# Audio tower on one core: norm factors ahead in GpSimd's queue, parts of the row maxima as upper halves, causal mask of the natural scores added by VectorE

## The chip, the cores and the metric

One Trainium2 chip, of which the program uses one core. The metric is the device time of one execution in microseconds. The kernel before takes 606.0 us, the median of 3 runs (605.38 to 606.32).

## The reference, cut to what matters

The input is 32 rows of 256 time steps with 128 features. Three layers follow each other, each adding to its input except the first:

```
h = windows of 5 steps of x (256 -> 252 tokens), 640 features, @ W + b           # tokeniser
a = layernorm(h);  xn = layernorm(a) * gamma + beta                              # two norms in a row
q, k, v = split(xn @ w_qkv)              # 8 heads of 16
attn = softmax(where(causal, -inf, q @ k.T / 4));  h = h + (attn @ v) @ w_out + b_out + a
z = layernorm(h);  probs = softmax(z @ Wr + br);  e = argmax(probs);  G = max(probs)
h = h + G * (relu(z @ W1[e] + b1[e]) @ W2[e] + b2[e])                            # one expert of 8
```

## The kernel before, in words

Stage A handles the 32 rows of the batch one after another, 252 tokens each, kept as two halves of 126 tokens on the partitions. It is a pipeline written out by hand: each engine runs one `step(i)` for each i, and a step holds work of up to eight rows at once, each at another lag (`i.lag(d)` is row i - d). The first 10 steps and the last ones are unrolled, the rest is a loop over four steps. Every engine executes its queue strictly in order, and waits on semaphores for the others, so the order of the calls in the five `step` functions is the schedule. Stage B then reads the tokens back, sorted by expert, in 70 tiles.

What row i goes through in stage A, by lag:

- Lag 0: the tokeniser's matmuls (`conv`), VectorE's `tokens` and the mean and variance (`mv`); GpSimd's `norm_factors` (lines 480 to 495) makes the factors of the norm by a power of -0.5, `rstd`, 1.04 us on line 492; VectorE's `normalise` (line 806) waits for it, TensorE transposes and projects q and k (`z_transpose`, `project_qk`, line 1039), ScalarE's `qk_copy` (line 588) copies them. GpSimd's `add_bias` (line 502) prepares the residual.
- Lag 0 to 1: fp32 accuracy is kept in bf16 matmuls by splitting each value into three bf16 parts (`first_rest` on line 781, `second_parts` on line 597, `third_parts` on line 774), which go through HBM into the stacked tiles Q and K.
- Lag 2: the natural scores (`scores`, lines 1059 to 1064), queries on the partitions, only to find each query's maximum. A half-row of 126 queries takes 126 keys, the other 252: 378 columns (TRI) for a head in a PSUM bank. A third matmul (line 1063) adds a mask, 0 or -1e30, to the two diagonal blocks. VectorE's `row_max` (line 742) reduces the 3 x 126 columns to three negated maxima. After the eighth head `negate_max`, `max_part0`, `max_rest`, `max_part1` and `max_part2` (lines 750 to 768) join them to two and split them into three bf16 parts.
- Lag 3: TensorE's `max_transpose` (line 1100) and ScalarE's `nmaxT_copy` (line 608) bring these parts into rows 96 to 98 of Q.
- Lag 4: the transposed scores with the maximum already subtracted (`scores_T`), ScalarE's exp (`exp_scores`, line 568), GpSimd's `keep_causal` (line 477), which sets the entries above the diagonal to zero, and `values`.
- Lag 5: output projection, residual, mean and variance (`mv2`) on VectorE.
- Lag 6: GpSimd's `norm_factor2` (lines 511 to 516), ScalarE's `normalise2` (line 638), router logits and the choice of the expert.
- Lag 7: ranks, and GpSimd's `scatter` (line 527), two indirect DMAs that write the row's records into the expert's bin in HBM. It waits for `normalise2` of its row.

GpSimd's order in a step, for heads 0 to 7 of lag 4: mask 0, `norm_factor2` of lag 6, masks 1 and 2, `scatter` of lag 7 (first half), mask 3, `norm_factors` of lag 0, masks 4 and 5, `scatter` (second half), masks 6 and 7, `add_bias`. ScalarE's: exp 0, `second_parts`, exp 1, `nmaxT_copy`, `oT_copy`, exp 2, `normalise2` of lag 6, `v_copy`, exp 3, and so on to `zT_copy`, the residual's two instructions, `qk_copy` and exp 7.

## Time and profile before

| | |
|---|---|
| median of 3 runs | 606.0 us |
| the profiled execution | 606.83 us, its span 605.1 us |
| TensorE busy | 483.5 us, 80% |
| VectorE busy | 442.3 us, 73% |
| GpSimd busy | 392.3 us, 65% |
| ScalarE busy | 358.9 us, 59% |
| granted TensorE clock, mean | 0.918 |

Stage A fills the first 490 us or so of the span, stage B the last 100. The busy shares are means over both and over the time in which the pipeline fills and drains. How to read the rows further down: a timeline row gives the start, the duration, the engine, the line and the tiles (output, then inputs); an instruction can begin before the one ahead of it on its engine has ended, so the distance between two starts is what an instruction costs the queue. In a group of a line, the mean duration is followed by the idle time of the engine just before it and by what ended that idle time.

### The profile page before, as it was taken

Reading aid. Unit: us, or ns where it says so; the run is one execution under the profiler, and the core shown is the slowest. Engines: PE = TensorE matmul, PEld = TensorE weight load, DVE = VectorE, ACT = ScalarE, POOL = GpSimd, SP = SyncE. Lnnn points to the kernel's source line nnn. Section 1 sums busy time; section 2 is a strip of 40 time slices with the busy share of each in tenths; the row PEclk is TensorE's granted clock in tenths of the full one; section 3 lists DMA queues with packets and bytes.
Section 4 is the critical chain, followed back from the end, with each engine's and each line's share of the span. In section 5 each row is a group of like instructions: output and inputs, shape, how many; then the busy total and the mean of one; then the engine's idle time right before and its main releaser. Section 6 shows DMA issues by size and latency. Waiting matters only on the chain.

```text
span 605.1 us, 17544 instructions
## 1 busy us (share of the span) xinstructions
PE 483.5 (80%) x4393; PEld 400.7 (66%) x4393; DVE 442.3 (73%) x1685; ACT 358.9 (59%) x910; POOL 392.3 (65%) x766
## 2 busy tenths in 40 slices
PE   5788899898898899899889889999787517877660
PEld 4576787777777777777777777777564315666550
DVE  4666788888878888888887888888885444756650
ACT  1434677677676677667777677777766205544430
POOL 3213557776777776777777776677767423777774
PEclk9687999999999999999999999999999657877885
DMA  2333553533344433333344433333320035555530
GB/s 79 87 111 92 149 161 116 145 115 109 108 136 122 119 116 104 112 112 109 107 114 126 127 114 112 104 103 105 106 88 28 27 105 158 165 146 152 154 96 19
DMA packets 67456, 67.44 MB, mean 111 GB/s; under 512 B 35139, under 2 KB 58447, under 8 KB 67410
## 3 DMA queue, kind: packets, MB, share of 16 engines
q1 hardware_dynamic: 60498, 53.92, 32.0%
q0 software_dynamic: 6336, 12.47, 6.3%
q10 hardware_dynamic: 576, 0.53, 0.3%
q8 instruction: 19, 0.31, 0.2%
q14 instruction: 27, 0.22, 0.1%
HBM read 40.46 MB, written 26.48 MB: 111 GB/s over the span
## 4 chain that ended last, share of the span: by engine, by line
POOL 23%; issue 23%; PE 20%; DVE 12%; ACT 7%; DMA 7%; DVEq 2%; POOLq 2%; SPq 2%; ACTq 0%
PE ps L1039 6%; POOL rstd L492 5%; POOL rstd L514 4%; POOL P L477 4%; DMA out_dram<-y,tile_in 3%; ACT P L568 3%; PE ps L1019 3%; DVE z L806 2%; PE ps L1029 2%; DVEq L303 2%; PE ps L1127 2%; POOL base L502 2%; ACT qk L588 2%; POOL out_dram L553 2%; POOL bins L527 1%
## 5 line engine op out<-in xcount | busy, mean ns | idle before, releaser
L477 POOL TENSOR_SCALAR_AFFINE_SELECT P<-P 126x252 f32<-126x252 f32 x256 | 113.0, 453 | 80.8 <-ACT P L568 79.1
L742 DVE TENSOR_REDUCE nmax<-ps 126x3 f32<-126x378 f32 x256 | 137.7, 541 | 14.1 <-PE ps L1063 11.9
L568 ACT ACTIVATE P<-ps 126x378 f32<-126x378 f32 x256 | 121.0, 485 | 37.3 <-PE ps L1075 35.8
L553 POOL DMA_INDIRECT out_dram<-y,tile_in x70 | 69.9, 999 | 35.6 <-DVE y L982 18.0
L527 POOL DMA_INDIRECT bins<-rec,slot x64 | 69.3, 1082 | 29.9 <-issue 18.4
L1019 PE MATMUL ps<-tok_w_sb,xT 128*126 128x128 f32 x640 | 86.2, 285 | 1.4 <-DMA tok_b_sb<-in_L_tok_b_dram 1.4
L1019 PEld LDWEIGHTS ps<-tok_w_sb,xT 128*126 128x126 f32 x640 | 81.4, 202 | 2.0 <-DMA tok_b_sb<-in_L_tok_b_dram 1.8
L1073 PE MATMUL ps<-Q,K 99*126 99x252 bf16 x256 | 74.1, 290 | 0.6 <-ACT P L568 0.6
L1063 PE MATMUL ps<-causal,ident_bf 126*126 126x252 bf16 x256 | 70.5, 275 | 0.0
L1061 PE MATMUL ps<-K,Q 96*126 96x252 bf16 x256 | 70.3, 275 | 0.0
L1059 PE MATMUL ps<-K,Q 96*126 96x126 bf16 x256 | 58.2, 227 | 3.1 <-DMA K<-splits 1.6
L1075 PE MATMUL ps<-Q,K 99*126 99x126 bf16 x256 | 55.7, 218 | 0.0
L806 DVE TENSOR_SCALAR z<-h,mv,rstd 126x128 f32<-126x128 f32 x64 | 25.3, 405 | 41.4 <-POOL rstd L492 41.3
L1230 PE MATMUL ps<-tT,expert 128*128 128x128 f32 x140 | 37.9, 359 | 21.7 <-DVE expert L968 21.7
L1230 PEld LDWEIGHTS ps<-tT,expert 128*128 128x128 f32 x140 | 26.1, 232 | 29.5 <-DVE expert L968 26.0
L697 ACT ACTIVATE hidT<-ps,expert 128x128 f32<-128x128 f32 x70 | 25.8, 368 | 33.1 <-PE ps L1230 30.3
L968 DVE COPY expert<-experts 128x385 f32 x70 | 25.4, 367 | 26.0 <-issue 26.0
L1073 PEld LDWEIGHTS ps<-Q,K 99*126 99x126 bf16 x256 | 34.9, 136 | 14.2 <-issue 12.4
L1086 PE MATMUL ps<-P,V 126*32 126x252 f32 x512 | 42.7, 390 | 0.5 <-POOL P L477 0.4
L1059 PEld LDWEIGHTS ps<-K,Q 96*126 96x126 bf16 x256 | 34.7, 136 | 6.9 <-DMA K<-splits 3.0
L1075 PEld LDWEIGHTS ps<-Q,K 99*126 99x126 bf16 x256 | 35.2, 138 | 2.1
L514 POOL TENSOR_TENSOR rstd<-var_e,neg_half 126x2 f32<-126x2 f32 x32 | 34.2, 1069 | 2.7
(167 smaller groups left out, 1278.5 us busy)
## 6 DMA issues: line engine op xcount, KB each, us to landing
splits<-parts SPq DMA_DIRECT2D x96, 126.0 KB, 2.3
Q<-splits SPq DMA_DIRECT2D x96, 126.0 KB
K<-splits SPq DMA_DIRECT2D x96, 126.0 KB
tile_in<-bins SPq DMA_DIRECT2D x70, 129.0 KB, 2.1
xt<-in_x_dram SPq DMA_DIRECT2D x32, 128.0 KB, 2.5
out_dram<-y,tile_in POOLq DMA_INDIRECT x70, 2.2
experts<-in_L_ffn_W_dram SPq DMA_DIRECT2D x2, 512.0 KB
bins<-rec,slot POOLq DMA_INDIRECT x64, 3.3
```

The costliest lines, as they stand in the source:

```text
L477: g.affine_select(out=diag, in_=diag, compare_op=ALU.is_ge, fill=0.0, base=0, pattern=[[0, 2], [1, HALF]], channel_multiplier=-1).then_inc ...
L527: g.indirect_dma_start(bins, bass.IndirectOffsetOnAxis(ap=slot[0:HALF, c, n:n + 1], axis=0), rec[0:HALF, c, n, :], None, bounds_check=E * ...
L553: g.indirect_dma_start(out.rearrange("b t u -> (b t) u"), bass.IndirectOffsetOnAxis(ap=tile_in[:, t.r % RING, IDCOL:REC].bitcast(I32), axi ...
L568: a.activation(P[0:HALF, hd, :], ps[0:HALF, TRN + hd % 2, 0:TRI], ACT.Exp).then_inc(exp_sb, 1)
L742: v.tensor_reduce(nmax3[0:HALF, b.r % 2, hd, :], ps[0:HALF, NAT + hd % 2, 0:TRI].rearrange("p (c s) -> p c s", c=3), AX.X, ALU.max, negate ...
L1019: last = mm(ps[0:HALF, M1, n * D:(n + 1) * D], xT[:, b.r % 2, n * HALF + k:(n + 1) * HALF + k], tok_w_sb[:, k, :], start=(k == 0), stop=(k ...
L1059: mm(ps[0:HALF, bank, 0:HALF], Q[0:ROWS, c, hd, 0:HALF], K[0:ROWS, c, hd, 0:HALF], start=True, stop=False, skip_group_check=True)
L1061: mm(ps[0:HALF, bank, HALF:TRI], Q[0:ROWS, c, hd, HALF:T], K[0:ROWS, c, hd, :], start=False, stop=False, skip_group_check=True)
L1063: mm(bass_diag(ps[0:HALF, bank, 0:TRI]), ident_bf[0:HALF, 0:HALF], causal[0:HALF], start=False, stop=True, skip_group_check=True).then_inc ...
L1073: mm(ps[0:HALF, bank, 0:T], K[0:MROWS, c, hd, 0:HALF], Q[0:MROWS, c, hd, :], start=True, stop=True, skip_group_check=True)
L1075: mm(ps[0:HALF, bank, T:TRI], K[0:MROWS, c, hd, HALF:T], Q[0:MROWS, c, hd, HALF:T], start=False, stop=True, skip_group_check=True).then_in ...
L1230: mm(ps[:, 2 + c, 0:128], expert[:, b.r % 4, 0:D], tT[:, c, :], start=True, stop=True).then_inc(hid_ps, 1)
```

## The change

It has three parts.

GpSimd's step runs `norm_factors` and then the first `scatter` after mask 3 (before: `scatter` after mask 2, `norm_factors` after mask 3). `norm_factor2` moves from behind mask 0 of the next step (lag 6) to the end of the step (lag 5), behind `add_bias`. On ScalarE `normalise2` moves from behind exp 2 to behind exp 1, so ahead of `nmaxT_copy`, `oT_copy` and exp 2.

The mask matmul of the natural scores is dropped. `row_max` is instead two `tensor_tensor_reduce` instructions: each adds the fp32 mask tile to a block of scores, writes the sum to a scratch tile `masked` and the maximum to one column of `rowmax`. The first takes the 126 columns of the first half, the second the 252 of the other.

The maxima are negated by one instruction. Their bf16 parts are no longer rounded and stored as bf16: a part is the upper 16 bits of the fp32 value (`upper`, a strided view), and the rest is the fp32 value less that. TensorE transposes the strided views. The six instructions on VectorE's queue after the last head (two in `negate_max`, then `max_part0`, `max_rest`, `max_part1`, `max_part2`) become three, all placed ahead of `first_rest`.

```diff
--- before.py
+++ after.py
@@ -91,7 +91,7 @@
         o_bias = sb("o_bias", [128, 2, D])
         ident = sb("ident", [128, 128])
         ident_bf = sb("ident_bf", [128, 128], BF16)
-        causal = sb("causal", [128, 2, HALF], BF16)
+        causal = sb("causal", [128, T])
         before = sb("before", [128, HALF], BF16)
         ones_bf = sb("ones_bf", [128, HALF], BF16)
         one_col = sb("one_col", [128, 1])
@@ -127,10 +127,9 @@
         Q = sb("Q", [128, 4, HEADS, T], BF16)
         K = sb("K", [128, 4, HEADS, T], BF16)
         V = sb("V", [128, 4, 2, HEADS, 32])
-        nmax3 = sb("nmax3", [128, 2, HEADS, 3])
-        nmax = sb("nmax", [128, 2, HEADS])
-        nmax_rest = sb("nmax_rest", [128, 2, HEADS])
-        nmax_parts = sb("nmax_parts", [128, 2, 2, PARTS, HEADS], BF16)
+        rowmax = sb("rowmax", [128, 2, 2, HEADS])
+        masked = sb("masked", [128, 2, TRI])
+        nmax = sb("nmax", [128, 2, 2, PARTS, HEADS])
         nmaxT = sb("nmaxT", [PARTS * HEADS, 2, T], BF16)
         P = sb("P", [128, HEADS, TRI])
         oT = sb("oT", [128, 2, T])
@@ -204,7 +203,7 @@
         third_out = [sem(f"third_out{n}") for n in range(2)]
         stack_in = [sem(f"stack_in{n}") for n in range(2)]
         nat_ps, max_sb = sem("nat_ps"), sem("max_sb")
-        nm_sb, nmp1, nmr1, nmp2, nmp3 = (sem(n) for n in ("nm_sb", "nmp1", "nmr1", "nmp2", "nmp3"))
+        nm_sb, nmp2, nmp3 = (sem(n) for n in ("nm_sb", "nmp2", "nmp3"))
         nmT_ps, nmT_sb = sem("nmT_ps"), sem("nmT_sb")
         max_in = [sem(f"max_in{n}") for n in range(2)]
         trn_ps, exp_sb, sel_sb, av_ps = sem("trn_ps"), sem("exp_sb"), sem("sel_sb"), sem("av_ps")
@@ -277,6 +276,10 @@
 
             return parts[:, c, 2 - n:4 + n:1 + 2 * n, :]
 
+        def upper(a):
+
+            return a.bitcast(BF16)[..., 1::2]
+
         def bass_diag(a):
 
             return bass.AP(a.tensor, a.offset, [list(a.ap[0]), [T, 2], [1, HALF]])
@@ -443,14 +446,14 @@
             link(g.affine_select(out=ident[:], in_=ident[:], compare_op=ALU.is_equal, fill=0.0, base=0,
                                  pattern=[[-1, 128]], channel_multiplier=1))
             g.tensor_copy(ident_bf[:], ident[:]).then_inc(s_ident, 1)
-            g.memset(causal[:], 0.0)
+            link(g.memset(causal[:], 0.0))
             g.memset(ones_bf[:], 1.0)
             g.memset(neg_half[:], -0.5)
             g.memset(one_e[:], 1.0)
             link(g.memset(before[:], 1.0))
 
-            link(g.affine_select(out=causal[:], in_=causal[:], compare_op=ALU.is_ge, fill=NEG, base=0,
-                            pattern=[[0, 2], [-1, HALF]], channel_multiplier=1))
+            link(g.affine_select(out=causal[:, HALF:T], in_=causal[:, HALF:T], compare_op=ALU.is_ge, fill=NEG, base=0,
+                            pattern=[[-1, HALF]], channel_multiplier=1))
 
             link(g.affine_select(out=before[:], in_=before[:], compare_op=ALU.is_gt, fill=0.0, base=0,
                             pattern=[[1, HALF]], channel_multiplier=-1))
@@ -529,20 +532,22 @@
                                      oob_is_err=False).then_inc(scattered[b.r % 4], 16)
 
             def step(i):
-                b, r, q = i.lag(4), i.lag(6), i.lag(7)
+                b, u, q = i.lag(4), i.lag(5), i.lag(7)
                 for hd in range(HEADS):
                     if b.live():
                         keep_causal(b, hd)
-                    if hd == 0 and r.live():
-                        norm_factor2(r)
-                    if hd == 2 and q.live():
-                        scatter(q, 0)
-                    if hd == 3 and i.live():
-                        norm_factors(i)
+                    if hd == 3:
+                        if i.live():
+                            norm_factors(i)
+                        if q.live():
+                            scatter(q, 0)
                     if hd == 5 and q.live():
                         scatter(q, 1)
-                    if hd == 7 and i.live():
-                        add_bias(i)
+                    if hd == 7:
+                        if i.live():
+                            add_bias(i)
+                        if u.live():
+                            norm_factor2(u)
 
             pipeline(pool, step)
 
@@ -670,7 +675,7 @@
                         exp_scores(b, hd)
                     if hd == 0 and i.lag(1).live():
                         second_parts(i.lag(1))
-                    if hd == 2 and r.live():
+                    if hd == 1 and r.live():
                         normalise2(r)
                     if hd == 6:
                         if i.live():
@@ -739,33 +744,30 @@
             def row_max(b, hd):
 
                 wait(dve, nat_ps, b, per=HEADS, upto=hd + 1)
-                v.tensor_reduce(nmax3[0:HALF, b.r % 2, hd, :],
-                                ps[0:HALF, NAT + hd % 2, 0:TRI].rearrange("p (c s) -> p c s", c=3),
-                                AX.X, ALU.max, negate=True).then_inc(max_sb, 1)
-
+                wait(dve, max_sb, b, per=HEADS, upto=hd - 1)
+                wait_apart(dve)
+                v.tensor_tensor_reduce(masked[0:HALF, hd % 2, 0:HALF], ps[0:HALF, NAT + hd % 2, 0:HALF], causal[0:HALF, HALF:T],
+                                       1.0, NEG, ALU.add, ALU.max, rowmax[0:HALF, b.r % 2, 0, hd:hd + 1])
+                v.tensor_tensor_reduce(masked[0:HALF, hd % 2, HALF:TRI], ps[0:HALF, NAT + hd % 2, HALF:TRI], causal[0:HALF],
+                                       1.0, NEG, ALU.add, ALU.max, rowmax[0:HALF, b.r % 2, 1, hd:hd + 1]).then_inc(max_sb, 1)
 
             def negate_max(b):
                 c = b.r % 2
                 wait(dve, max_sb, b, per=HEADS)
-                v.tensor_copy(nmax[0:HALF, 0, :], nmax3[0:HALF, c, :, 0])
-                v.tensor_tensor(nmax[0:HALF, 1, :], nmax3[0:HALF, c, :, 1], nmax3[0:HALF, c, :, 2], ALU.min).then_inc(nm_sb, 1)
-
-            def max_part0(b):
+                wait(dve, nmT_ps, b.lag(2))
+                wait_apart(dve)
+                v.tensor_scalar(nmax[0:HALF, c, :, 0, :], rowmax[0:HALF, c], -1.0, None, ALU.mult).then_inc(nm_sb, 1)
+
+            def max_part1(b):
+                c = b.r % 2
                 wait(dve, nm_sb, b)
-                wait(dve, nmT_ps, b.lag(2))
-                v.tensor_copy(nmax_parts[0:HALF, b.r % 2, :, 0, :], nmax[0:HALF]).then_inc(nmp1, 1)
-
-            def max_rest(b):
-                wait(dve, nmp1, b)
-                v.tensor_tensor(nmax_rest[0:HALF], nmax[0:HALF], nmax_parts[0:HALF, b.r % 2, :, 0, :], ALU.subtract).then_inc(nmr1, 1)
-
-            def max_part1(b):
-                wait(dve, nmr1, b)
-                v.tensor_copy(nmax_parts[0:HALF, b.r % 2, :, 1, :], nmax_rest[0:HALF]).then_inc(nmp2, 1)
+                v.tensor_tensor(nmax[0:HALF, c, :, 1, :], nmax[0:HALF, c, :, 0, :], upper(nmax[0:HALF, c, :, 0, :]),
+                                ALU.subtract).then_inc(nmp2, 1)
 
             def max_part2(b):
+                c = b.r % 2
                 wait(dve, nmp2, b)
-                v.tensor_tensor(nmax_parts[0:HALF, b.r % 2, :, 2, :], nmax_rest[0:HALF], nmax_parts[0:HALF, b.r % 2, :, 1, :],
+                v.tensor_tensor(nmax[0:HALF, c, :, 2, :], nmax[0:HALF, c, :, 1, :], upper(nmax[0:HALF, c, :, 1, :]),
                                 ALU.subtract).then_inc(nmp3, 1)
 
             def third_parts(b):
@@ -924,9 +926,8 @@
                     v.memset(K[ROWS:MROWS, 2 * i.n:2 * i.n + 2], 1.0).then_inc(s_fill, 1)
                 turn((row_max, n, 5), (hits, r), (record_id, r))
                 turn((first_hit, r), (row_max, n, 6), (one_expert, r), (exp_sum, r))
-                turn((residual, u), (row_max, n, 7), (residual_stats, u), (negate_max, n), (residual_moments, u), (max_part0, n),
-                     (record_gate, r), (max_rest, n), (first_rest, i), (max_part1, n))
-                turn((max_part2, n))
+                turn((residual, u), (row_max, n, 7), (residual_stats, u), (negate_max, n), (residual_moments, u), (max_part1, n),
+                     (record_gate, r), (max_part2, n), (first_rest, i))
 
             pipeline(dve, step)
 
@@ -1058,9 +1059,7 @@
                 wait(pe, max_sb, b, per=HEADS, upto=hd - 1)
                 mm(ps[0:HALF, bank, 0:HALF], Q[0:ROWS, c, hd, 0:HALF], K[0:ROWS, c, hd, 0:HALF], start=True, stop=False,
                    skip_group_check=True)
-                mm(ps[0:HALF, bank, HALF:TRI], Q[0:ROWS, c, hd, HALF:T], K[0:ROWS, c, hd, :], start=False, stop=False,
-                   skip_group_check=True)
-                mm(bass_diag(ps[0:HALF, bank, 0:TRI]), ident_bf[0:HALF, 0:HALF], causal[0:HALF], start=False, stop=True,
+                mm(ps[0:HALF, bank, HALF:TRI], Q[0:ROWS, c, hd, HALF:T], K[0:ROWS, c, hd, :], start=False, stop=True,
                    skip_group_check=True).then_inc(nat_ps, 1)
 
             def scores_T(b, hd):
@@ -1098,7 +1097,7 @@
                 wait(pe, nmT_sb, b.lag(1))
                 for n in range(2):
                     last = tp(ps[0:PARTS * HEADS, MID, n * HALF // 2:(n + 1) * HALF // 2].bitcast(BF16),
-                              nmax_parts[0:HALF, b.r % 2, n].rearrange("p s h -> p (s h)"), ident_bf[0:HALF, 0:HALF])
+                              upper(nmax[0:HALF, b.r % 2, n].rearrange("p s h -> p (s h)")), ident_bf[0:HALF, 0:HALF])
                 last.then_inc(nmT_ps, 1)
 
             def heads_transpose(b):
```

## Rows read from the trace of the kernel before

**Rows 1.** Busy by stretch: us, busy us (count) of PE, PEld, DVE, ACT, POOL; clock, DMA, GB/s.

```profile
194.56:359.50 164.94, 148.41 (x1519) 124.63 (x1521) 139.22 (x540) 117.57 (x290) 121.89 (x253) 1.00 0.39 114
```

**Rows 2.** Chain of waits, 190 to 280 us: start, us, engine, output, line.

```profile
208.55 1.05 POOL rstd L492
...
211.41 1.13 PE ps L1039 x4
...
222.16 1.05 POOL rstd L492
```

**Rows 3.** GpSimd's timeline, two stretches: start, us, engine, line, operation, tiles.

```profile
120.63 0.72 POOL L514 TENSOR_TENSOR rstd<-var_e,neg_half 126x2 f32<-126x2 f32 x1
...
214.59 0.91 POOL L477 TENSOR_SCALAR_AFFINE_SELECT P<-P 126x252 f32<-126x252 f32 x1 [2.11 <-ACT P L568]
215.47 0.72 POOL L502 TENSOR_TENSOR base<-base_h,o_bias 126x256 f32 x1
216.15 0.40 POOL L477 TENSOR_SCALAR_AFFINE_SELECT P<-P 126x252 f32<-126x252 f32 x1
216.52 0.18 POOL L511 TENSOR_SCALAR neg_m<-mv 126x2 f32<-126x2 f32 x1
...
217.05 1.18 POOL L514 TENSOR_TENSOR rstd<-var_e,neg_half 126x2 f32<-126x2 f32 x1
...
219.77 1.08 POOL L527 DMA_INDIRECT bins<-rec,slot  x1 [0.53 <-issue]
220.87 0.42 POOL L477 TENSOR_SCALAR_AFFINE_SELECT P<-P 126x252 f32<-126x252 f32 x1
221.37 0.19 POOL L487 TENSOR_SCALAR var_e<-mv 126x2 f32<-126x2 f32 x1
```

**Rows 4.** ScalarE's timeline, 213 to 228 us.

```profile
216.59 0.36 ACT L608 COPY nmaxT<-ps 24x252 bf16<-24x252 bf16 x1 [0.33 <-PE ps L1100]
217.28 0.58 ACT L613 COPY oT<-ps 128x504 f32<-128x504 f32 x1 [0.33 <-PE ps L1089]
217.76 0.49 ACT L568 ACTIVATE P<-ps 126x378 f32<-126x378 f32 x1
218.53 0.88 ACT L638 ACTIVATE rec<-rec,neg_mz,rstd 126x128 f32<-126x128 f32 x2 [0.28 <-POOL neg_mz L516]
219.32 0.35 ACT L602 COPY V<-ps 126x256 f32<-126x256 f32 x1
219.57 0.48 ACT L568 ACTIVATE P<-ps 126x378 f32<-126x378 f32 x1
```

**Rows 5.** VectorE's timeline, 213 to 228 us.

```profile
214.56 0.68 DVE L781 TENSOR_TENSOR rest<-qk,parts 128x504 f32<-128x504 f32 x1
...
216.96 0.68 DVE L774 TENSOR_TENSOR parts<-rest,parts 128x504 bf16<-128x504 f32 x1
...
217.64 0.54 DVE L742 TENSOR_REDUCE nmax<-ps 126x3 f32<-126x378 f32 x1
218.09 0.16 DVE L903 CAST slot<-slot_f 126x2 int32<-126x2 f32 x1
218.16 0.42 DVE L786 TENSOR_TENSOR h<-ps,tok_b_sb 126x256 f32<-126x256 f32 x1
```

**Rows 6.** VectorE's groups by line in that stretch: xcount | busy us, mean ns | idle.

```profile
L806 DVE TENSOR_SCALAR z<-h,mv,rstd 126x128 f32<-126x128 f32 x24 | 10.0, 420 | 16.1 <-POOL rstd L492 16.1
...
L768 DVE TENSOR_TENSOR nmax_parts<-nmax_rest,nmax_parts 126x16 bf16<-126x16 f32 x12 | 8.0, 663 | 0.4
...
L764 DVE CAST nmax_parts<-nmax_rest 126x16 bf16<-126x16 f32 x12 | 4.5, 375 | 0.0
...
L844 DVE TENSOR_TENSOR lg<-ps,b_r_sb 126x16 f32<-126x16 f32 x12 | 2.1, 175 | 5.0 <-PE ps L1146 5.0
```

**Rows 7.** TensorE's timeline, 200 to 213.5 us.

```profile
208.19 0.27 PE L1063 MATMUL ps<-causal,ident_bf 126*126 126x252 bf16 x1
208.30 0.38 PE L1121 MATMUL ps<-ident,cn 126*128 126x126 f32 x2
```

## The prediction

> **What bounds the kernel now.** I read four views, in this order. First the busy time by stretch for twelve rows in the middle of stage A [rows 1]: all five engines are busy between 71% and 90% of the stretch, at full clock, and no engine is full. 164.94 us over 12 rows of the batch (each line's x12 in [rows 6]) is 13.75 us a row. TensorE carries 148.41 / 12 = 12.37 us of it and VectorE 139.22 / 12 = 11.60 us; ScalarE and GpSimd about 10 us. So what sets 13.75 us is a loop of waits between engines, and the chain of waits names it [rows 2]: from one `rstd` of line 492 to the next it is 222.16 - 208.55 = 13.61 us (every fourth row takes some 0.4 us more at the loop's turn, hence 13.75).
>
> The loop, read from GpSimd's and ScalarE's own timelines [rows 3, 4]: `rstd` starts at 208.55; VectorE normalises, TensorE transposes and projects q and k (1.13 us in [rows 2]), ScalarE copies them, then runs the exp of head 7, GpSimd masks head 7 and ends `add_bias` at 215.47 + 0.72 = 216.19. That is 7.64 us, call it part one. Part two: GpSimd masks head 0, runs `norm_factor2`, masks heads 1 and 2, waits for ScalarE's `normalise2` and issues `scatter` (1.08 us), masks head 3, and starts `norm_factors` at 221.37: 5.18 us. Then 0.79 us to the next `rstd`. Sum 13.61. VectorE's row of line 806 confirms it: it sat idle 16.1 us over 12 rows for that `rstd`, 1.34 us a row [rows 6], so VectorE is a follower with about that much room.
>
> **GpSimd's and ScalarE's new order.** `norm_factors` no longer stands behind `scatter`, and `norm_factor2` comes ahead of the mask of head 0. GpSimd's side of part two loses 0.37 us (mask of head 0, 216.15 to 216.52) and 1.10 us (scatter, 219.77 to 220.87), and the wait for `normalise2`. But the mask of head 3 still stands ahead of `norm_factors`, it needs the exp of head 3, and `normalise2` moves on ScalarE from behind the exp of head 2 to behind the exp of head 1. So the maxima's copy, the copy of `oT` and the exp of head 2, which ran while GpSimd worked on `norm_factor2`, now queue behind it. Part two becomes, in start-to-start times of [rows 3, 4]: `norm_factor2` and the hand-over to ScalarE, 216.52 to 218.53, 2.01; `normalise2` 0.79; maxima's copy 0.28 (0.36 less the overlap of 0.08 to 0.10 that its neighbours show); `oT` 0.48; exp of head 2 0.41; V's copy 0.25; exp of head 3 whole 0.48; mask of head 3 with its gaps 0.54. Sum 5.24 us, against 5.18. As the edit stands it replaces a GpSimd queue by a ScalarE queue of the same length.
>
> The gain must come from collisions. The `rstd` of line 514 takes 1.18 us where VectorE's `third_parts` (line 774, 216.96 to 217.64) starts just before it, and 0.72 in a row where they are apart [rows 3, 5]. VectorE gets later by its wider row maxima (below) and `norm_factor2` earlier by 0.37 us, so I expect this pair to miss each other mostly: -0.46. In part one the mask of head 7 is stretched too, from 0.40 to 0.91 us, by VectorE's `first_rest` (line 781, 214.56 to 215.24) [rows 3, 5]; `first_rest` now comes three wider maxima later and can fall on the mask, on `add_bias` or behind both: between -0.5 and 0. The loop's bounds are so 13.61 - 0.38 - 0.50 = 12.7 and 13.61 + 0.06 = 13.7. I take the line 514 pair gone and the other kept: 13.61 + 0.06 - 0.46 = 13.2 us. `scatter` itself now stands behind `norm_factors`, some 1.9 us later. Behind it is the mask of head 4, which nothing needs until the second half of the values; its transfer is awaited only by line 825, four rows on.
>
> **The mask on VectorE.** Removed: one reduce over 378 elements a head. Start to start it takes 217.64 to 218.09, 0.45 us, not its 0.54 of duration [rows 5]: the next instruction begins some 0.09 before the end. Added: two instructions with one PSUM and one SBUF input, over 126 and 252 elements. The nearest row has the same kinds of input: line 786, 256 elements, 0.42 us [rows 5]; with line 844 (16 elements, 0.175 us, [rows 6]) a straight line gives 0.29 and 0.41 us, or 0.20 and 0.33 start to start. Neither showed a stall from GpSimd, so I count none. Each also writes a second result, the maximum; how, no row here shows. From below that is free: 0.53 us a head. From above each of the two maxima is a small instruction and nothing overlaps: 0.29 + 0.41 + 2 x 0.16 = 1.02 us. I take two small instructions that follow on as line 903 does, 0.07 us each (218.09 to 218.16, [rows 5]), as most of VectorE's small work there does: 0.67 us a head, +0.22, 8 times that +1.7 us a row of the batch.
>
> The Trainium skill, page "VectorE: DVE Perf Modes", section "Two Vector instructions with no wait between them", says that an operation which also writes out its accumulator is two instructions; its rules for authors add that the number of VectorE operations is what costs, not semaphores. No run here shows it. By it there are four instructions a head where one stood, which speaks for the costlier half of the range.
>
> **The maxima's parts.** Removed: lines 750, 751, 756, 760, some 0.1 us each by their neighbours' pace, and lines 764 and 768, 0.38 and 0.66 us long because they wait while GpSimd works [rows 6]; together 0.4 + 1.0 = 1.4 us. Added: three small ones, ahead of `first_rest`, 0.35 us. If they too must wait for GpSimd they cost up to 0.9. Net -1.05, bounds -1.05 and -0.5. The waits that `row_max` and `negate_max` gain are for VectorE's own work two heads back and for a transpose two rows back, both long done, so nothing queues behind them. The parts are ready about a microsecond earlier, so TensorE's `max_transpose` and ScalarE's copy don't wait; both are off the loop.
>
> VectorE's sum: 11.60 + 1.7 - 1.05 = 12.25 us, plus 0.3 us of short waits that stay (logits 5.0 / 12 = 0.4 in [rows 6], shrinking). 12.55 us is below 13.2: its wait for `rstd` shrinks from 1.34 to some 0.6 us, and hides the wider maxima. If that cover is gone they cost in full. Bounds: 0.53 us a head gives 11.4; 1.02 gives 11.6 + 4.6 - 1.05 + 0.3 = 15.4.
>
> **The mask off TensorE.** The matmul of line 1063 takes the queue 0.11 us (208.19 to 208.30, [rows 7]), not its modelled 0.27: 8 x 0.11 = 0.9 us a row, from 12.37 to 11.5. It is not on the loop (the q and k projection is), so it gives nothing directly, but without it TensorE's 12.4 would be the next bound at once.
>
> **Sum.** The loop is closed in 24 intervals (all lags live from row 7 to 31). 24 x (13.2 - 13.6) = -10 us, and -1 for the fewer waits while the pipeline fills and drains. The mask tile made once in fp32 instead of bf16 lies ahead of the first row, where GpSimd waits for data anyway: nothing. The profiled execution took 606.8 (span 605.1 and 1.7 around it), 0.8 above the median: 596 against it, 595 against the median of 606.0.
>
> **Rivals.**
> - VectorE becomes the bound (slower). Place: the 16 new instructions a row. It decides from the point where 11.6 + 8 (p - 0.45) - 1.05 + 0.3 passes 13.75, so at p = 0.81 us a head, against my 0.67. For it: the second result is unseen in the trace, and VectorE already is 84% busy. Against: small operations follow each other at 0.07 to 0.08 us everywhere. At p = 0.91 the row takes 14.5 us: +0.8 x 24 = +19, 625 us; at the upper bound 15.4, +40, 646.
> - Loop exchanged, not shortened (same). `normalise2` ahead of four ScalarE instructions costs the 1.5 us that `scatter` and the mask of head 0 gave, and the collisions stay as they are: 13.61 + 0.06, nothing won. For it: my own sum of 5.24 against 5.18. Against: both stretched durations depend on an alignment that the new order changes. 606 us.
> - All collisions vanish and VectorE keeps up (much faster): 12.7 us a row by the loop, VectorE at 12.55 just below. -0.95 x 24 and the edges, -26: 580 us. Against: `first_rest` has to miss two GpSimd instructions in a row.
> - A lower TensorE clock, as it idles more: the stretch was at 1.00 with TensorE 90% busy [rows 1]; at 84% it may or may not stay. I give it no chance of its own.
>
> **Chances.** Forecast 0.48 (own range 587 to 602), VectorE bound 0.28, exchanged 0.14, much faster 0.10. Range 580 to 624: it takes in the fast end and VectorE's bound up to p = 0.90. A measurement here can tell about 0.2%, 1.2 us. Faster: 0.48 + 0.10 + a third of the exchanged case = 0.62; same 0.07; slower 0.31.
>
> **What would show it.** Right: rows from `rstd` to `rstd` of line 492 some 13.2 us apart; line 514 near 0.72 us; VectorE's wait at `normalise` down to about 0.6 us but not gone; no `scatter` on the chain between the mask of head 3 and `norm_factors`; ScalarE's `normalise2`, the `oT` copy and two exps on the chain in its place; the head's maxima 0.67 us start to start. Wrong: a chain that runs along VectorE's row maxima with no idle time before `normalise`; a small instruction of 0.15 us or more after each new one; the clock row below 1.00 in stage A; line 514 still at 1.18.

## The result, and the profile after

The changed kernel takes 617.04 us (median of 4 runs, 615.32 to 620.55) against 605.69 us before: a ratio of 1.0196, 95% interval [1.0144, 1.0248]. It is slower, by 1.4 to 2.5%. The forecast was 595 us and faster; 617 lies inside its range of 580 to 624, on the other side of no change, and only because the range had been widened for a VectorE that became the bound. That did not happen, so the range held by luck. The profiled execution took 615.7 us (span 613.9), 8.9 more than the one before.

First the busy time by stretch, for the same stretch as [rows 1]. The second row is a turn of VectorE's loop; the last four are 3 us windows around two places where TensorE had gaps (columns: stretch, length, busy us of PE, PEld, DVE, ACT and POOL with their counts, granted clock, DMA share, GB/s).

```profile
194.56:359.50 164.94, 142.03 (x1386) 117.61 (x1385) 135.38 (x781) 111.45 (x285) 116.81 (x249) 0.97 0.38 112
177.61:192.37 14.76, 12.41 (x125) 10.18 (x123) 10.69 (x64) 9.89 (x26) 9.63 (x22) 1.00 0.38 107
340.00:343.00 3.00, 1.79 (x13) 1.43 (x14) 2.21 (x13) 2.53 (x8) 1.26 (x5) 0.96 0.04 9
343.00:346.00 3.00, 3.00 (x23) 2.22 (x26) 2.17 (x14) 1.23 (x3) 2.12 (x5) 0.50 0.68 191
...
352.00:355.00 3.00, 1.40 (x23) 0.85 (x21) 0.63 (x5) 1.92 (x6) 2.34 (x7) 1.00 0.16 48
...
358.00:361.00 3.00, 3.00 (x17) 2.75 (x16) 2.32 (x14) 1.13 (x3) 1.94 (x6) 0.50 0.42 120
```

Every engine is less busy than in [rows 1], VectorE too (135.4 against 139.2 us, though with 781 instructions instead of 540). A part of that is only that the stretch now holds 11.8 rows of the batch instead of 12; over the 24 rows VectorE's work went from 278.5 to 274.4 us. TensorE has 6.4 us less, without the mask's matmuls. Nothing became full; the time went into waits. An ordinary row of the batch is a little shorter than in [rows 2]: 205.83 to 219.22, 13.39 us. GpSimd's timeline shows what it is made of:

```profile
212.10 1.24 POOL L505 TENSOR_TENSOR base<-base_h,o_bias 126x256 f32 x1
213.32 0.18 POOL L514 TENSOR_SCALAR neg_m<-mv 126x2 f32<-126x2 f32 x1
...
213.84 1.03 POOL L517 TENSOR_TENSOR rstd<-var_e,neg_half 126x2 f32<-126x2 f32 x1
...
215.12 0.76 POOL L480 TENSOR_SCALAR_AFFINE_SELECT P<-P 126x252 f32<-126x252 f32 x2
217.32 0.40 POOL L480 TENSOR_SCALAR_AFFINE_SELECT P<-P 126x252 f32<-126x252 f32 x1 [1.44 <-ACT P L573]
217.95 0.40 POOL L480 TENSOR_SCALAR_AFFINE_SELECT P<-P 126x252 f32<-126x252 f32 x1 [0.23 <-ACT P L573]
218.44 0.19 POOL L490 TENSOR_SCALAR var_e<-mv 126x2 f32<-126x2 f32 x1
...
219.22 1.01 POOL L495 TENSOR_TENSOR rstd<-var_e,neg_half 126x4 f32<-126x4 f32 x1
```

From the end of `base` (213.34) to the norm factors (218.44) is 5.10 us, where [rows 3] had 5.18. `scatter` is gone from this stretch, and 1.44 + 0.23 us of idle time stand in its place: GpSimd has masked heads 0 and 1 and waits for the exps of heads 2 and 3. ScalarE's timeline shows why they are late; both halves of `normalise2` (L643), the maxima's copy and the copy of `oT` come first:

```profile
215.18 0.88 ACT L643 ACTIVATE rec<-rec,neg_mz,rstd 126x128 f32<-126x128 f32 x2 [1.39 <-POOL neg_mz L519]
215.96 0.34 ACT L613 COPY nmaxT<-ps 24x252 bf16<-24x252 bf16 x1
216.21 0.56 ACT L618 COPY oT<-ps 128x504 f32<-128x504 f32 x1
216.68 0.47 ACT L573 ACTIVATE P<-ps 126x378 f32<-126x378 f32 x1
217.06 0.34 ACT L607 COPY V<-ps 126x256 f32<-126x256 f32 x1
217.31 0.47 ACT L573 ACTIVATE P<-ps 126x378 f32<-126x378 f32 x1
```

ScalarE itself stood idle for 1.39 us ahead of `rec`, for GpSimd's `neg_mz`, with copies and an exp queued behind it that [rows 4] had run in that time. The profile's groups give the sums over the kernel (after the bar: busy us, mean ns, then idle time and its releaser):

```profile
L751 DVE CUSTOM_DVE_ANT_0 masked<-ps,causal 126x252 f32<-126x252 f32 x256 | 106.0, 414 | 0.2 <-issue 0.2
L749 DVE CUSTOM_DVE_ANT_0 masked<-ps,causal 126x126 f32<-126x126 f32 x256 | 72.7, 284 | 43.4 <-PE ps L1062 29.4
...
L643 ACT ACTIVATE rec<-rec,neg_mz,rstd 126x128 f32<-126x128 f32 x64 | 28.1, 486 | 44.3 <-POOL neg_mz L519 44.3
...
L1110 PE MATMUL ps<-ident,oT 128*126 128x128 f32 x128 | 22.7, 304 | 31.7 <-ACT oT L618 31.7
```

The same two groups in the kernel before, where `rec` waited 10.4 us and TensorE's transpose of `oT` 1.2 us:

```profile
L638 ACT ACTIVATE rec<-rec,neg_mz,rstd 126x128 f32<-126x128 f32 x64 | 28.1, 487 | 10.4 <-POOL neg_mz L516 10.4
...
L1111 PE MATMUL ps<-ident,oT 128*126 128x128 f32 x128 | 19.5, 274 | 1.2 <-ACT oT L613 1.2
```

VectorE's timeline shows the new maxima and, in its first line, something that stage A of the trace of before has nowhere: 2.69 us in which VectorE waits for nothing that the profile shows.

```profile
187.23 0.29 DVE L749 CUSTOM_DVE_ANT_0 masked<-ps,causal 126x126 f32<-126x126 f32 x1 [2.69 <-issue]
...
204.22 0.29 DVE L749 CUSTOM_DVE_ANT_0 masked<-ps,causal 126x126 f32<-126x126 f32 x1
204.44 0.08 DVE L749 DVE_READ_ACCUMULATOR2_ANT rowmax<- 126x1 f32 x1
204.44 0.42 DVE L751 CUSTOM_DVE_ANT_0 masked<-ps,causal 126x252 f32<-126x252 f32 x1
204.78 0.08 DVE L751 DVE_READ_ACCUMULATOR2_ANT rowmax<- 126x1 f32 x1
204.78 0.25 DVE L815 RECIPROCAL rsum<-ps 126x16 f32<-126x16 f32 x1
```

Such a stand-still of 2.6 to 2.9 us comes at each of the four turns of the loop, every fourth row; VectorE's waits for `issue` at this line sum up to (us, times, longest; the fifth, 0.8 us, is elsewhere):

```profile
DVE masked L749 <- issue: 11.7, 5, 2.9
```

It reaches the row through the mean and variance `mv`, which VectorE makes late. GpSimd's timeline, behind the stand-still at 187.23:

```profile
191.59 0.19 POOL L490 TENSOR_SCALAR var_e<-mv 126x2 f32<-126x2 f32 x1 [1.30 <-DVE mv L801]
```

The instruction queue of the DMA moved 51 packets where it had moved 27 (packets, MB, share):

```profile
q14 instruction: 51, 0.42, 0.3%
```

**Where the 8.9 us come from**, by starts of `rstd` (L492 before, L495 after):

| stretch | before | after | difference |
|---|---|---|---|
| until row 7's `rstd` | 98.42 | 96.84 | -1.6 |
| 24 rows | 328.7 | 333.3 | +4.6 |
| last `rstd` to last `bins` scatter (the drain) | 64.9 | 71.5 | +6.6 |
| from there to the end | 113.0 | 112.3 | -0.7 |

In the middle, 18 rows of 13.5 on average gained 4.3 us together. Three turns of about 14.8 (13.99 before) lost 3.5 us, and three further rows in which the granted clock fell to 0.50 for a while lost 5.5: 16.30 and 15.55 (343.20 to 375.05; the fourth turn lies in the first of them) and the last row, 14.66. In the drain the rows of `norm_factor2` became longer: starts of its `rstd` from 435.59 to 482.18 over five rows before (46.6 us), from 438.63 to 491.74 after (53.1).

### The profile page after: what moved, and what is told of

It reads as the page before. It is cut to its first block, busy times and chain, and to the rows that moved or that the text cites. A ratio compares the mean times of both kernels' runs of the same rounds, so it can differ in the third digit from the quotient of the medians.

```text
span 613.9 us, 17982 instructions
## 1 busy us (share of the span) xinstructions
PE 470.2 (77%) x4137; PEld 384.8 (63%) x4137; DVE 439.1 (72%) x2357; ACT 348.0 (57%) x910; POOL 388.4 (63%) x766
## 4 chain that ended last, share of the span: by engine, by line
PE 29%; issue 19%; POOL 18%; DVE 11%; ACT 10%; DMA 5%; DVEq 3%; SPq 2%; POOLq 1%; ACTq 1%
PE ps L1040 5%; POOL base L505 4%; POOL rstd L517 4%; DMA out_dram<-y,tile_in 3%; PE ps L1110 3%; PE ps L1085 3%; PE ps L1145 3%; ACT oT L618 2%; PE ps L1072 2%; ACT P L573 2%; DVEq L306 2%; PE ps L1137 2%; POOL out_dram L558 2%; PE ps L1126 2%; POOL P L480 2%
## 5 line engine op out<-in xcount | busy, mean ns | idle before, releaser
L480 POOL TENSOR_SCALAR_AFFINE_SELECT P<-P 126x252 f32<-126x252 f32 x256 | 101.8, 410 | 84.4 <-ACT P L573 81.0
L751 DVE CUSTOM_DVE_ANT_0 masked<-ps,causal 126x252 f32<-126x252 f32 x256 | 106.0, 414 | 0.2 <-issue 0.2
L749 DVE CUSTOM_DVE_ANT_0 masked<-ps,causal 126x126 f32<-126x126 f32 x256 | 72.7, 284 | 43.4 <-PE ps L1062 29.4
L530 POOL DMA_INDIRECT bins<-rec,slot x64 | 67.2, 1050 | 32.9 <-issue 24.6
L1060 PE MATMUL ps<-K,Q 96*126 96x126 bf16 x256 | 60.1, 235 | 22.0 <-DVE rowmax L751 13.7
L1062 PE MATMUL ps<-K,Q 96*126 96x252 bf16 x256 | 71.8, 281 | 0.0
L643 ACT ACTIVATE rec<-rec,neg_mz,rstd 126x128 f32<-126x128 f32 x64 | 28.1, 486 | 44.3 <-POOL neg_mz L519 44.3
L1110 PE MATMUL ps<-ident,oT 128*126 128x128 f32 x128 | 22.7, 304 | 31.7 <-ACT oT L618 31.7
L1072 PEld LDWEIGHTS ps<-Q,K 99*126 99x126 bf16 x256 | 35.9, 140 | 14.8 <-issue 12.4
L1085 PE MATMUL ps<-P,V 126*32 126x252 f32 x512 | 44.3, 404 | 0.4 <-POOL P L480 0.3
L505 POOL TENSOR_TENSOR base<-base_h,o_bias 126x256 f32 (+1 forms) x32 | 33.6, 1050 | 8.2 <-ACT base_h L636 8.2
```

Of the source, the lines that this page charges most:

```text
L480: g.affine_select(out=diag, in_=diag, compare_op=ALU.is_ge, fill=0.0, base=0, pattern=[[0, 2], [1, HALF]], channel_multiplier=-1).then_inc ...
L530: g.indirect_dma_start(bins, bass.IndirectOffsetOnAxis(ap=slot[0:HALF, c, n:n + 1], axis=0), rec[0:HALF, c, n, :], None, bounds_check=E * ...
L749: v.tensor_tensor_reduce(masked[0:HALF, hd % 2, 0:HALF], ps[0:HALF, NAT + hd % 2, 0:HALF], causal[0:HALF, HALF:T], 1.0, NEG, ALU.add, ALU. ...
L751: v.tensor_tensor_reduce(masked[0:HALF, hd % 2, HALF:TRI], ps[0:HALF, NAT + hd % 2, HALF:TRI], causal[0:HALF], 1.0, NEG, ALU.add, ALU.max, ...
L1060: mm(ps[0:HALF, bank, 0:HALF], Q[0:ROWS, c, hd, 0:HALF], K[0:ROWS, c, hd, 0:HALF], start=True, stop=False, skip_group_check=True)
L1062: mm(ps[0:HALF, bank, HALF:TRI], Q[0:ROWS, c, hd, HALF:T], K[0:ROWS, c, hd, :], start=False, stop=True, skip_group_check=True).then_inc(na ...
```

## The experiments

**One edit of the order at a time.** GpSimd's order and ScalarE's `normalise2` can be moved apart, on the kernel before and on the changed one. e1 takes both, e5 only GpSimd's, e13 only ScalarE's; e2 takes only ScalarE's back from the change:

```diff
# e1: step() of GpSimd as in the change, and on ScalarE
-                    if hd == 2 and r.live():
+                    if hd == 1 and r.live():
                         normalise2(r)
# e5: step() of GpSimd as in the change, hd == 2 kept
# e13: hd == 1 alone, step() of GpSimd as before
# e2: the changed kernel with hd == 2; e11: with hd == 3 (and written out)
# e3: the changed kernel with both orders as before
```

> The kernel before with the new order of GpSimd's and ScalarE's queues alone; mask and maxima as before. Theory A (the loss has two causes: VectorE stands still 2.7 us at each turn of its loop, and normalise2 ahead of the oT copy lengthens the drain and the rows): no stand-still at the turn, rows between turns 13.3 to 13.7 us apart, the drain from the last norm factors to the last scatter some 68 us instead of 63: 606 to 612 us. Rival B (the reorder is good, the whole loss is VectorE's turn): 598 to 602 us.

Measured: 604.57 us, ratio 0.9968 [0.9955, 0.9981], between the two ranges. Rows of 13.3 to 13.6 (13.44 on average), no longer at the turn; the drain 69.3 us (64.9 before).

> The mask on VectorE and the upper halves alone, with the old order on GpSimd and ScalarE. Theory A: VectorE still stands still at the turn (5 times 2 to 3 us, of which some 1.0 to 1.4 us reach the time), rows between turns about 13.6 us: 608 to 613 us. Rival C (the wider maxima cost nothing, even at the turn): 604 to 607 us.

Measured: 616.54 us, 1.0162 [1.0143, 1.018]. Above the 608 to 613 us expected. Rows of 13.66 as before, but turns of 15.5 us, VectorE with 11.1 us of issue stand-still, the clock 0.97 over the loop, drain 63.1 us. The row behind a turn takes 13.86 us where the clock stayed at 1.00 and 14.9 to 15.3 behind the three turns where it fell. So the new order is not alone to blame: mask and upper halves in the old order lose 10 us at and behind the turns.

> The changed kernel with normalise2 back behind the exp of head 2; all else as changed. Theory A: the drain gets back to about 63 us and TensorE's wait for the oT copy (31.7 us in total) falls below 5: 606 to 611 us, the turns still cost 1 us more than before. Rival B: no difference from the changed kernel, 615 to 619 us, since the turn is what costs.

Measured: 590.46 us, 0.9753 [0.9687, 0.9819]. Some 15 us below the range expected. Rows of 12.3 to 12.8, TensorE's wait for `oT` 1.1 us over the kernel instead of 31.7, drain 63.8, turns still 14.7 to 15.0. One line of ScalarE's order is worth 26.6 us between this kernel and the changed one.

> The kernel before with GpSimd's new order alone; ScalarE's normalise2 stays behind the exp of head 2. Theory A (the place of normalise2 on ScalarE decides, both in the rows and in the drain): part two of the loop falls to norm_factor2 2.0, normalise2 0.8, V's copy 0.25, exp 0.5, mask 0.5 = 4.1 us instead of 5.2, so rows 12.5 us apart if TensorE's 12.4 us of work allow it, 12.6 to 12.9 rather; drain 64 us; no stand-still at the turn: 578 to 590 us. Rival E (without the mask moved off it, TensorE holds the rows at 13.3 us): 596 to 602 us.

Measured: 585.84 us, 0.9661 [0.9637, 0.9684]; rows of 12.8, turns 13.0, drain 65.6. GpSimd's order alone, on the kernel before, wins 21 us.

> The kernel before with one edit: ScalarE's normalise2 behind the exp of head 1 instead of head 2; GpSimd's order is the old one. If ScalarE's queue is what counts, part two of the loop (base ended to the norm_factors' start) becomes mask 0 0.37 + norm_factor2 and hand-over 2.01 + normalise2 0.79 + maxima 0.28 + oT 0.48 + exp 2 0.49 + mask 2 0.45 + scatter 1.3 + mask 3 0.5 = some 6.7 us instead of 5.2: rows of about 15 us and a time of 640 to 650 us. Rival: the rec that comes earlier frees scatter earlier and hides the delay of exp 2: rows of 13.6 us, 604 to 610 us.

Measured: 664.04 us, 1.0949 [1.0909, 1.0989], above even the 640 to 650 us of a ScalarE queue that counts in full. Rows of 15.62, where the clock fell and where it stayed at 1.00 alike; drain 71.8; the rival that hides the delay is out. GpSimd's timeline of it shows the price: the mask of head 1 (first line) still starts at once, the mask of head 2 waits 1.79 us for the exp that now stands behind `rec`, and the scatter and the norm factors stand behind that mask. (The idle time ahead of the scatter is no part of the price: [rows 3] has 0.53 us there.)

```profile
237.75 0.41 POOL L477 TENSOR_SCALAR_AFFINE_SELECT P<-P 126x252 f32<-126x252 f32 x1
239.95 0.41 POOL L477 TENSOR_SCALAR_AFFINE_SELECT P<-P 126x252 f32<-126x252 f32 x1 [1.79 <-ACT P L568]
241.05 1.08 POOL L527 DMA_INDIRECT bins<-rec,slot  x1 [0.69 <-ACT P L568]
```

From `base`'s end (235.46) to the norm factors is 7.19 us, where 6.7 had been worked out and [rows 3] has 5.18. So the early `normalise2` costs some 2 us a row where GpSimd's order is the old one (e13 against before). Where it is the new one it costs 0.6 us with the mask on TensorE (e1 against e5: 13.44 and 12.86) and 1.0 us with the mask on VectorE. In the drain it costs 4 to 8 us. The early `normalise2` is a loss by itself, and in e1 it ate nearly all that GpSimd's order gives.

> Changed kernel, VectorE written out, normalise2 one place further back, behind the exp of head 3. Theory A says that the place decides by what stands behind it: GpSimd's mask of head 3 and with it norm_factors no longer wait for it, but z3's transposition on TensorE and all behind it do. If the norm factors' loop is what is left: rows below 12.3 us, 566 to 572. If VectorE's and TensorE's own work (12.3 and 11.5 us a row) is what is left: 572 to 576, and more where TensorE waits for z3: 576 to 582.

Measured: 577.18 us, 0.9508 [0.9477, 0.954]: a head later still is not better than behind exp 2 (e6 below, 573.48). TensorE now waits 27.6 us over the kernel for `rec`, which had been named as the price.

**The stand-still at the turn.** VectorE's loop is written for four rows; the change makes its body longer. `wait_apart` adds a semaphore increment that nothing waits for, so the body of the kernel before can be made longer with no work in it; and the loop can be written out. Counts are of the built program's instructions on VectorE in the body of the loop: 279 before, 273 in e7, 397 in the changed kernel (its 64 accumulator reads come on top).

```diff
# e8, e9, e14, e15: the kernel before, N = 6, 3, 4, 5 (bodies of 471, 375, 407, 439)
             wait(dve, nat_ps, b, per=HEADS, upto=hd + 1)
+            for n in range(N):
+                wait_apart(dve)
             v.tensor_reduce(...
# e4: the changed kernel, e6: e2's kernel, e12: the kernel before, each with VectorE's stage A
# written out: for i in range(NB + LAST): step(Row(0, i)), no loop
-            pipeline(dve, step)
+            pipeline(dve, step, straight=True)
# e10: e6 with all five engines written out
```

> The kernel before with six semaphore increments of VectorE ahead of each head's reduce: no data work, but its loop body has 470 instructions, as many as the changed kernel's with its accumulator reads. Theory A' (the stand-still at the turn comes from the length of VectorE's loop body alone): idle time for issue of 2 to 3 us at each of five turns, and rows of 15 us there. Rival F (it comes from the new instruction's kind): no stand-still, though the fillers may make every row somewhat longer.

> The kernel before with three semaphore increments of VectorE ahead of each head's reduce instead of six: its loop body has 374 built instructions (before 278, changed 397). Theory A' (the length of the body makes the stand-still): an idle time for issue of 1.5 to 3 us once at each turn, shorter than the 3.4 of six, and rows between turns nearer to 13.7 than six's 14.7: 612 to 630 us. Rival F (six increments slowed VectorE so much that the turn only showed it): no idle time above 0.5 us at the turn, and the rows there no longer than the others by more than before's 0.4.

> The kernel before with 4 semaphore increments of no use after each row maximum on VectorE (loop body of 407 built instructions). Theory of loop-body length: at 375 the turn of the loop costs VectorE 0.6 us and at 471 3.4 us; if the cost begins below 407 the turns show an issue stand-still of 1 to 3 us and rows of 14.5 to 16 us at the turn, if not they stay within 0.6 us of the other rows. Rival: the stand-still comes from something else than length, then neither this run nor the next shows one. The fillers themselves slow each row to 13.8 to 14.1 us, as the 3 increments did.

> The same with 5 increments (loop body of 439 built instructions, close to the changed kernel's 461). Theory of loop-body length: a stand-still of 2 to 3 us at each turn in VectorE, rows of 16 to 17 us there against some 14.2 in the others. Rival: no stand-still, turns within 0.6 us of the other rows.

| kernel | body | time, ratio | stand-still at a turn | ordinary row, turn | instruction packets |
|---|---|---|---|---|---|
| before | 279 | 605.7 | none | 13.6, 14.0 | 27 |
| e9 | 375 | 611.89, 1.0097 [1.0065, 1.0129] | 0.5 | 13.7 to 14.1, 14.1 | 30 |
| e14 | 407 | 635.75, 1.05 [1.0475, 1.0524] | 3.2 to 3.5 | 14.1 to 14.4, 17.0 to 17.3 | 51 |
| e15 | 439 | 644.42, 1.0643 [1.0622, 1.0664] | 3.3 to 3.5 | 14.3 to 14.6, 17.1 to 17.4 | 52 |
| e8 | 471 | 653.32, 1.0773 [1.0714, 1.0832] | 3.4 | 14.75, 17.5 to 17.7 | 58 |

The lines at a turn, from VectorE's timelines of e9 and of e14:

```profile
192.29 0.55 DVE L744 TENSOR_REDUCE nmax<-ps 126x3 f32<-126x378 f32 x1 [0.54 <-issue]
```

```profile
199.12 0.55 DVE L744 TENSOR_REDUCE nmax<-ps 126x3 f32<-126x378 f32 x1 [3.24 <-issue]
```

The stand-still appears with length alone, between 375 and 407 instructions of this kernel's kinds, and hardly grows after that. The expectations had it grow: 1.5 to 3 us were expected of e9, which shows 0.5, and at most 3 us of e14 and e15, which show up to 3.5. The increments also made each row longer, and the granted clock fell at each turn of e8, e14 and e15, so the stand-still itself is read here, and not the time of the kernel.

> The changed kernel with all 39 steps of stage A written out on VectorE alone, so no loop and no turn there; the other four engines keep their loops. Theory A: the 2.7 us stand-stills vanish, every fifth row is 1.0 to 1.4 us shorter, and the clock doesn't dip in mid stage A: 617 - 5 to 12 = 605 to 612 us. Rival D (VectorE's instruction stream is fetched at a limited rate whatever its form, and the turn only shows it): the stand-still is spread over the rows and the time stays 615 to 620.

Measured: 613.03 us, 1.0115 [1.0057, 1.0173], just above the range expected. VectorE's issue time fell from 11.7 to 3.2 us (0.7 at most), but only 4 us of time came back, which is less than the spread of e4's runs (609 to 617): this kernel's loop has other long rows.

> The kernel before with VectorE's stage A written out, nothing else. Theory A: its short body paid nothing at the turn, so 604 to 607 us, as before. Rival G (written-out code is faster by itself, for its waits are for constants and need no register arithmetic): 595 to 602 us.

Measured: 604.62 us, 0.9977 [0.995, 1.0005]: where there is no stand-still, writing out gives nothing.

> The changed kernel with normalise2 behind the exp of head 2 and stage A written out on VectorE alone. Theory A: the turn's 2.4 us of lost time go, five times, but rows of straight code also paid now and then (four rows of 14.7 us in the changed kernel written out so): 590 - 4 to 10 = 580 to 586 us. Rival D (the fetch is a matter of rate): 589 to 592.

Measured: 573.48 us, 0.9477 [0.9436, 0.9518], the fastest of all, and 6.5 us below the range expected. Rows of 12.3 to 12.9 with no long turn, 12.49 on average over the 24 rows where e2 has 13.01. GpSimd's timeline, and ScalarE's, of the same row (lines stand a few further down than in the changed kernel: L484 for L480, L521 for L517, L647 for L643):

```profile
216.92 1.03 POOL L521 TENSOR_TENSOR rstd<-var_e,neg_half 126x2 f32<-126x2 f32 x1
...
218.20 1.12 POOL L484 TENSOR_SCALAR_AFFINE_SELECT P<-P 126x252 f32<-126x252 f32 x3
219.94 0.41 POOL L484 TENSOR_SCALAR_AFFINE_SELECT P<-P 126x252 f32<-126x252 f32 x1 [0.62 <-ACT P L577]
220.43 0.19 POOL L494 TENSOR_SCALAR var_e<-mv 126x2 f32<-126x2 f32 x1
```

```profile
217.28 0.58 ACT L622 COPY oT<-ps 128x504 f32<-128x504 f32 x1 [0.18 <-PE ps L1092]
217.76 0.49 ACT L577 ACTIVATE P<-ps 126x378 f32<-126x378 f32 x1
218.25 0.88 ACT L647 ACTIVATE rec<-rec,neg_mz,rstd 126x128 f32<-126x128 f32 x2
219.04 0.35 ACT L611 COPY V<-ps 126x256 f32<-126x256 f32 x1
219.29 0.48 ACT L577 ACTIVATE P<-ps 126x378 f32<-126x378 f32 x1
```

`oT` and exp 2 run while GpSimd works on `norm_factor2`, `rec` starts with no wait, three masks follow each other, and only exp 3 is waited for. `base`'s end (216.42) to the norm factors is 4.01 us instead of 5.10: the 1.0 us of a row.

> As the changed kernel with normalise2 behind the exp of head 2, but stage A written out on all five engines. Theory A: only VectorE paid at the turn, so the others' loops cost little: 571 to 575 us, within 0.5% of the version with VectorE alone written out (573.5). Rival D (instruction fetch of all engines together becomes the limit): 578 us or more, with idle time for issue on TensorE.

Measured: 574.12 us, 0.9435 [0.9372, 0.9498], the same within its interval: only VectorE's turn costs.

**The parts of the maxima.** e7 is e5 with the upper halves as the maxima's parts, the mask still a matmul and one reduce a head:

> The kernel before with GpSimd's new order and the upper halves, normalise2 behind the exp of head 2, and the mask still a matmul on TensorE with one reduce a head on VectorE: VectorE's loop body stays short (272 built instructions, before 278, changed 397). Theory A: rows 12.4 to 12.9 us, no stand-still at the turn: 576 to 588 us, the fastest of all. Rival E: TensorE's queue bounds the rows at 13.2 us or more: 594 to 600.

Measured: 580.17 us, 0.9554 [0.9525, 0.9584]; rows of 12.7, turns no longer. Against e5 the parts give 5.7 us, and against e7 the mask on VectorE, written out (e6), 6.7 more. With the loop left rolled (e2) the mask loses 10.3.

**Why e4 is not at e1's 604.6.** Both have the new order and no stand-still of 1 us or more, and differ in mask and maxima; e4 has rows of 13.4 too, but three of 14.6 to 15.0, which are some 4 us of the 8, and its drain is 2.3 us longer. In windows of 3 us around the first of these, TensorE is busy for half of one window, and in the next the granted clock is 0.56; 0.50 is its lower level of 1.2 GHz:

```profile
122.00:125.00 3.00, 1.45 (x9) 1.25 (x10) 2.36 (x14) 2.46 (x8) 1.23 (x5) 0.87 0.08 24
125.00:128.00 3.00, 3.00 (x20) 2.53 (x22) 1.44 (x9) 1.62 (x5) 2.05 (x7) 0.56 0.72 198
```

It is the same picture as at 340 to 346 and 352 to 361 in the changed kernel. Over the whole loop the clock is 0.97 in the changed kernel and e3, 0.98 in e4, 0.99 in e2, and 1.00 in the kernel before, e1, e6 and e7. It is not the missing matmuls of the mask that bring it down: e13, e8, e14 and e15 keep them and have 0.97, 0.98, 0.98 and 0.97, while e6, e10 and e11 lack them and have 1.00. Two windows of e13:

```profile
317.00:320.00 3.00, 1.72 (x13) 1.30 (x14) 1.90 (x8) 2.68 (x8) 0.82 (x2) 1.00 0.01 4
320.00:323.00 3.00, 3.00 (x21) 2.30 (x23) 0.44 (x2) 1.26 (x4) 2.68 (x6) 0.51 0.77 222
```

What goes with the falls in all seventeen kernels is a long wait of TensorE, for `oT` or at VectorE's turn. In the eight kernels where the clock fell in the loop, TensorE's longest wait there was 1.47 to 2.55 us; in the nine where it stayed at 1.00, it was 0.49 to 1.12 us. The clock falls in some rows and not in others that look alike: why in these stays open, and no run changed this alone.

## Why the prediction was wrong

The forecast was -10 us for the 24 rows and -1 for filling and draining the pipeline; the profiled executions differ by +8.9. Three steps failed. The turns of the loop and the rows with a lowered clock were given no term: these six rows came out 8.9 us longer where 2.4 us shorter was forecast. The drain was counted among the gains and lost 6.6 us. The collisions were worth half of their term: 18 ordinary rows gained 4.3 us instead of 7.2.

- **What bounds the kernel: right.** The loop from `rstd` to `rstd` through VectorE, TensorE, ScalarE and GpSimd's queue set the row, and VectorE followed: its wait at `normalise` fell from 16.1 us over twelve rows [rows 6] to 5.3.
- **Part two, 5.24 against 5.18: right, and its meaning was missed.** It is 5.10 us in the trace, with ScalarE's instructions in the order written: one queue replaced by another of the same length. The same rows gave the alternative, `normalise2` left behind exp 2: 2.0 for `norm_factor2`, 0.79 + 0.25 + 0.48 on ScalarE and 0.54 for the mask, 4.06 us and rows of 12.5; e6 measured 4.01 and 12.5. The working priced the edit as it stood and never each half of it.
- **The collisions: wrong term.** L517 takes 1.03 us in ordinary rows, not 0.72 (it does at the turns): `third_parts` still starts just before it (213.59, L776). So part two gained 0.15 us there and not 0.46. The mask of head 7 is no longer stretched (the masks take 410 ns on average, 453 before), but `base` behind it is hit in its place: 1.24 us at L505, 1050 ns on average against 755. VectorE's two-input subtraction (L783) moved from head 7's mask to there:

```profile
212.09 0.67 DVE L783 TENSOR_TENSOR rest<-qk,parts 128x504 f32<-128x504 f32 x1
```

The expected -0.46 came to -0.2 a row: 13.4 instead of 13.2. The Trainium skill, page "SBUF — State Buffer", section "Who interferes with whom", says that a VectorE instruction with two SBUF inputs contends with GpSimd's reads and that one with at most one SBUF input, outside the 2-port modes, doesn't. The traces agree on both: such a pair moved and stayed a pair, and the new maxima (PSUM and SBUF) keep to 284 and 414 ns.
- **The maxima on VectorE: cheaper than written.** 0.21 + 0.34 = 0.55 us a head, start to start, against 0.67 forecast and 0.53 as the lower bound. Each is followed by an accumulator read of 81 ns, but that begins together with the next instruction (204.44, 204.78). By the Trainium skill, page "VectorE: DVE Perf Modes", section "Two Vector instructions with no wait between them", an operation that writes out its accumulator is two instructions; the trace agrees in their number, and here the second took no time of the queue. The rival "VectorE becomes the bound" fell: VectorE has 135.4 us of work in 164.9, or 11.4 us a row over the 24 rows, where 12.25 had been worked out.
- **The turn of the loop: no step.** The working noted 0.38 us at each turn and took it to stay. It counted VectorE's instructions only as time in the queue, not as length of a loop body. The step that failed is that their number was given no term: the turn costs 14.8 instead of 14.0 us, and 15 instead of 12.5 where the rest of the row is short (e2).
- **The drain: -1 forecast together with the filling, +6.6 and -1.6 measured.** It was taken for fewer waits. In the drain's rows there are no norm factors left that could come ahead of `scatter`, so GpSimd's order wins nothing, while `normalise2` still delays exp 2: GpSimd is idle 1.47 us ahead of the mask of head 2 in the first rows of it, and a row takes 53.1 / 5 = 10.6 us instead of 46.6 / 5 = 9.3. The drain is 69 to 72 us with the early `normalise2` (the changed kernel, e1, e4, e13) and 63 to 66 with it behind exp 2 (before, e2, e3, e5, e6, e7). The clock doesn't explain it: over the drain it is 0.77 in the changed kernel and in e2 alike, whose drain takes 63.8 us.
- **The clock: named as a rival, given no chance.** It fell to 0.50 in places, and three rows there took 16.30, 15.55 and 14.66 us: 5.5 us more than the same rows before. The working's 84% for TensorE was a slip as well: 11.5 us in a row of 13.2 is 87%, and the trace has 86% (287.7 us of 333.3).
- **The mask off TensorE: right.** 0.9 us a row was forecast; where the clock stayed at 1.00, TensorE is busy 11.4 us a row (e6, 272.9 us in 24 rows) and was 12.3 before.
- The nearest rival, "loop exchanged, not shortened" at 606 us, is right for the ordinary rows and for e1. The 11 us above it are the drain and the turns, with the clock. None of the rivals that were given a chance had that mechanism.

## What to carry to other kernels

When a change moves work on two engines, price each half alone and with the other left in place, also on the queue that it is moved to: here one half alone was worth -21 us and the other +59. Let an instruction that waits stand behind the work that can be done meanwhile; `normalise2` one exp earlier only held ScalarE's queue while it waited. Count what a rewrite does to the length of an unrolled loop body, and look for "issue" idle time at the turns: here it stood at some 3 us a turn, and with the loop written out the best kernel went from 590 to 573 us (e2, e6). Look at TensorE's longest waits too, not only at its busy share: in the changed kernel they grew from 0.9 to 1.7 us, and the rows in which its clock then fell lost 5.5 us.

## What was not expected of the hardware

- VectorE stands still for 2.6 to 3.5 us at a loop's turn once its body is long enough (375 instructions: 0.5 us; 397 in the changed kernel and 407 in e14: the full stand-still); with it the instruction queue's packets go from 27 or 30 to 51 to 58. With VectorE written out (e4) the changed kernel moves 41 packets and shows 0.7 us at most. The packets alone are no sign of it: e10, written out on all engines, moves 51 with no stand-still.
- A semaphore increment with nothing waiting for it is not free on VectorE: six a head made an ordinary row 14.75 us instead of 13.6.
- The second result of the custom two-input reduce is a separate instruction of 81 ns that starts with its successor; maximum and read together take 0.21 and 0.34 us of the queue.
- TensorE's granted clock goes to 0.50, its lower level of 1.2 GHz, in the middle of a loop that keeps TensorE busy for 86% of the time. In the places shown TensorE had been busy for 1.4 to 1.8 us of the 3 us before. In the kernel before and in eight others, whose waits on TensorE are shorter, the loop stays at 1.00.
